# One chain of Newton steps for two layer norms in an attention pipeline

**Profile.** One profiled execution on the slowest core, in us unless ns is written; L12 is line 12 of the kernel. 1 busy time (PEld: TensorE's weight loads), 2 busy tenths in 40 slices (PEclk: granted clock), 3 DMA queues, 4 the chain that ended last, 5 costly groups with the idle time before them and its releaser, 6 DMA issues.

```text
span 2632.3 us, 57937 instructions
## 1 busy us (share of the span) xinstructions
PE 2253.0 (86%) x16599; PEld 2003.3 (76%) x16615; DVE 1896.3 (72%) x8701; ACT 1678.0 (64%) x5240; POOL 1141.1 (43%) x1185
## 2 busy tenths in 40 slices
PE   5998887766666699999999999999999999999564
PEld 4887755555554588888888899999989899889453
DVE  5887666544443588888888887787788888888522
ACT  4777643222222577777777788888878788778253
POOL 6544100788887212222222234444436654554343
PEclk9999899777777899999999999999999999999787
DMA  2332200344444410000000155555437653773387
GB/s 80 103 103 83 81 22 5 72 74 73 73 73 73 107 43 26 26 25 27 27 26 27 34 153 155 153 146 157 138 113 232 205 167 105 215 210 109 101 263 215
DMA packets 282604, 271.28 MB, mean 103 GB/s; under 512 B 32796, under 2 KB 232058, under 8 KB 282289
## 3 DMA queue, kind: packets, MB, share of 16 engines
q1 hardware_dynamic: 231600, 195.90, 26.5%
q0 software_dynamic: 46080, 61.16, 9.8%
q10 hardware_dynamic: 4608, 10.52, 1.3%
HBM read 182.69 MB, written 86.84 MB: 102 GB/s over the span
## 4 chain that ended last, share of the span: by engine, by line
PE 54%; DVE 19%; POOL 13%; issue 8%; DMA 3%; SPq 2%; ACT 1%; DVEq 0%; POOLq 0%; ACTq 0%
POOL hbuf L815 7%; PE bank L2082 6%; PE bank L2169 6%; PE bank L2155 5%; PE bank L2090 5%; PE bank L2122 4%; PE bank L2130 4%; POOL xe L807 3%; PE bank L2081 3%; PE bank L2102 3%; PE bank L2103 3%; PE bank L2104 3%; DVE pr_place L1566 2%; PE bank L1890 2%; DVE nmax L1548 2%
## 5 line engine op out<-in xcount | busy, mean ns | idle before, releaser
L855 POOL DMA_INDIRECT spread_rows<-kb,pos x256 | 249.2, 974 | 457.9 <-ACT pr_place L1068 322.5
L869 POOL DMA_INDIRECT zbuf<-pc,kb x232 | 232.9, 1004 | 267.2 <-DVE pc L1728 217.8
L1066 ACT ACTIVATE pr_place<-bank,nmax 128x128 f32<-128x128 f32 x512 | 188.4, 368 | 209.2 <-DVE nmax L1548 206.4
L2082 PE MATMUL bank<-xT,gT 128*128 128x256 f32 x1024 | 306.3, 381 | 0.0
L2090 PE MATMUL bank<-ident,pr_place 128*128 128x128 f32 x1536 | 255.1, 275 | 49.6 <-DVE pr_place L1566 49.1
L2090 PEld LDWEIGHTS bank<-ident,pr_place 128*128 128x128 f32 x1536 | 190.5, 141 | 134.7 <-DVE pr_place L1559 65.6
L1566 DVE COPY pr_place<-bank 128x384 f32<-128x384 f32 x512 | 280.1, 547 | 2.5 <-PE bank L2090 2.4
L2169 PE MATMUL bank<-wvo_part,x_part 128*128 128x512 f32 x768 | 268.0, 457 | 0.0
L1076 ACT ACTIVATE bank<-causal 128x384 f32<-128x384 f32 x512 | 253.3, 495 | 19.8 <-PE bank L2207 3.6
L1547 DVE TENSOR_REDUCE nmax<-bank 128x1 f32<-128x128 f32 x512 | 143.0, 279 | 165.9 <-PE bank L2082 162.3
L2155 PE MATMUL bank<-x_part,wqk_part 128*128 128x256 f32 x1536 | 245.4, 296 | 1.7 <-DVE x_part L1673 1.2
(11 more groups left out here) (335 smaller groups left out, 6179.7 us busy)
## 6 DMA issues: line engine op xcount, KB each, us to landing
pa<-bundle SPq DMA_DIRECT2D x186, 321.0 KB
wu_more<-bundle SPq DMA_DIRECT2D x62, 321.0 KB
junk<-zbuf SPq DMA_DIRECT2D x32, 512.0 KB
kb<-spread_rows SPq DMA_DIRECT2D x232, 65.0 KB
xrow<-xr SPq DMA_DIRECT2D x32, 320.0 KB, 2.4
hbuf<-h SPq DMA_DIRECT2D x32, 256.0 KB
hx<-hbuf SPq DMA_DIRECT2D x64, 128.0 KB
h3buf<-h SPq DMA_DIRECT2D x64, 128.0 KB
```

The costliest lines, as they stand in the source:

```text
L2082: pe.matmul(s2[:, P:3 * P], g[:, P:2 * P], xT3[:, p], start=False, stop=True, skip_group_check=True)\
```

**Old kernel.**

| what | value |
|---|---|
| time, median of 3 runs | 2631.87 us (2628.14 to 2633.26) |
| profiled execution's own time | 2633.97 us |
| its span | 2632.3 us |
| TensorE matmul busy | 2253.0 us, 86% |
| VectorE busy | 1896.3 us, 72% |
| ScalarE busy | 1678.0 us, 64% |
| TensorE and VectorE busy in 1100 to 1500 us | 380.23 and 354.95 of 400 us |
| TensorE and VectorE busy in 1500 to 2350 us | 834.26 and 705.27 of 850 us |

**Reference program.**

```python
def _layernorm(x, axis=-1, eps=1e-05):
    m = jnp.mean(x, axis=axis, keepdims=True)
    v = jnp.var(x, axis=axis, keepdims=True)
    return (x - m) / jnp.sqrt(v + eps)
...
h = h + _L1_attn_ref(_layernorm(h, axis=-1), L1_attn_Wq, L1_attn_Wk, L1_attn_Wv, L1_attn_Wo, L1_attn_bo)
h = h + _L1_ffn_ref(_layernorm(h, axis=-1), L1_ffn_gate_w, L1_ffn_gate_b, L1_ffn_w1, L1_ffn_b1, L1_ffn_w2, L1_ffn_b2)
```

**Change tried.** In rounds 1 to 30 the norm of sequence n + 2 (p = 0 of the next round) has its statistics in slot (0, 4) and no longer in (1, 0), and its twelve root instructions are dropped from (1, 1) to (1, 3). The gate's root in (0, 6) and (0, 7) works on six columns, four of the gate and two of that sequence. Its normalisation stays in (1, 3). The variances and roots of both norms now lie in one tile each. The other sequences keep their own chain.

```diff
+        mvs = sb("mvs", [P, TG + 2, 2])
+        roots6 = sb("roots6", [P, 3, TG + 2])
+        mv4, mv3 = mvs[:, 0:TG], mvs[:, TG:TG + 2]
+        r4, r3 = roots6[:, :, 0:TG], roots6[:, :, TG:TG + 2]
...
+            def with_gate(n):
+                return n % 2 == 0 and 4 <= n < NB
+
+            def prep_before(n):
+                return sum(3 if with_gate(m) else PREP for m in range(n))
...
-                n_ = prep_now["steps"] = Steps(dve, prep_step, PREP * n)
+                n_ = prep_now["steps"] = Steps(dve, prep_step, prep_before(n))
...
             def prep_norm(n, p):
-                prep_now["steps"].wait()
+                (gate_steps["now"] if with_gate(n) else prep_now["steps"]).wait()
...
             def gate_stats(g):
                 n_ = gate_steps["now"] = Steps(dve, d_step, gate_steps["per"] * g)
+                gate_steps["width"] = TG + 2 if with_gate(2 * g + 4) else TG
...
             def gate_root(k):
                 if k < ROOT:
-                    inv_sqrt(k, gate_steps["now"], mv4[:, :, 1], r4[:, 0], r4[:, 1], r4[:, 2])
+                    w = gate_steps["width"]
+                    inv_sqrt(k, gate_steps["now"], mvs[:, 0:w, 1], roots6[:, 0, 0:w], roots6[:, 1, 0:w], roots6[:, 2, 0:w])
...
-                        if h in (1, 2, 3) and not (last and p == 1):
+                        if h in (1, 2, 3) and not (last and p == 1) and not with_gate(n + 1):
                             root = [prep_root, 5 * (h - 1), 1, 1]
...
-                        if h == 0 and not (last and p == 1):
+                        if h == 0 and not (last and p == 1) and not with_gate(n + 1):
                             prep_stats(n + 1, 1 - p, i + p)
+                        if (p, h) == (0, 4) and with_gate(n + 2):
+                            prep_stats(n + 2, 0, i + 1)
```

More of the change, by code:

```diff
@@ L232, in lm_tower @@
         st3 = sb("st3", [P, 2, 6])
-        mv3 = sb("mv3", [P, 2, 2])
-        r3 = sb("r3", [P, 3, 2])
+        mvs = sb("mvs", [P, TG + 2, 2])
+        roots6 = sb("roots6", [P, 3, TG + 2])
+        mv4, mv3 = mvs[:, 0:TG], mvs[:, TG:TG + 2]
+        r4, r3 = roots6[:, :, 0:TG], roots6[:, :, TG:TG + 2]
         xn3 = sb("xn3", [P, 2, C])
@@ L258, in lm_tower @@
         st4 = sb("st4", [P, TG, 6])
-        mv4 = sb("mv4", [P, TG, 2])
-        r4 = sb("r4", [P, 3, TG])
         lg4 = sb("lg4", [P, TG, E1])
```

**Outcome.** The edit cost 0.75% of the run time.

| runs | before | after | ratio, 95% interval |
|---|---|---|---|
| first chip, 8 runs each | 2632.06 us (2628.14 to 2634.32) | 2651.13 us (2648.61 to 2653.08) | 1.0075 [1.0064, 1.0086] |
| another chip, 11 and 6 runs | 2636.81 us (2632.40 to 2640.66) | 2651.30 us (2647.97 to 2656.92) | 1.0062 [1.0049, 1.0076] |

A forecast was written before the change was run, and what follows sets the result against it. TensorE was taken as almost full (380 of 400 us busy), its remaining waits being for VectorE's copy L1566. The sum was 2632 + 13 (early rounds) + 4 (expert-unit rounds) = 2649 us, range 2634 to 2657 us.

The forecast's parts named there:

- the removed work is worth nothing: Slots 1 to 3 of every second sequence: dropping twelve Newton instructions only lengthens VectorE's idle time, 0.77 us, before scores.
- two more columns cost nothing: Shared Newton chain: two more columns cost about nothing, as instructions last 0.15 us at two and at four columns.
- the moved statistics cost 14 x 0.94 = 13 us in the early rounds: Slot (0, 4), fourteen rounds before expert units: 0.94 us of statistics reaches TensorE's 1.29 us wait in full, 13 us.
- the sixteen rounds with expert units cost 4 us, at most 6: Sixteen later rounds: VectorE's 0.57 us idle swallows part, 0.37 us remains; at most 6 us, 4 if some have slack.
- the transfer which fills hx, the input of the moved statistics, cannot bite: The moved transfer costs nothing, because hx is filled a whole sequence ahead.
- The strongest way to the other side: VectorE's total work sets rounds: 1.1 us back in each of fourteen early rounds, 2617 us; faster by over 0.2%: 0.10.

**Why the prediction was right in its sum, and where its working was not.**

The main cause of the loss is the slot into which the statistics of every second sequence's norm were moved. VectorE spends 0.86 us on them there, in a stretch where it has no idle time until it releases TensorE, and a typical round ahead of the expert units (an early round) grew from 42.77 to 43.66 us. Moved there alone, without any shared Newton chain, they took the kernel from 2636.81 to 2653.86 us, beside 2651.30 us for the full change on the same chip; moved one slot earlier, with the shared chain in, they left it at 2635.48 against 2635.68 us. The forecast was a loss of 17 us, 13 us in the early rounds and 4 us in the later ones; the full change lost 19.1 and 14.5 us on two chips.

**That the removed work is worth nothing: held to within 3.4 us.** The prediction said that the twelve Newton instructions lie ahead of a wait for scores and that taking them out lengthens this idle time only. Dropped alone they changed the time by 3.4 us (2635.68 to 2632.29 us), a little beyond the noise, and in the fourteen rounds ahead of the expert units by 0.4 us in all. In the trace after the change the slots that they left show 2.73 us of idle time where there had been 1.59 us, and the next wait for scores is 0.77 us in both.

**That two more columns cost nothing: held.** In one early round the instructions of the chain last 0.15 to 0.17 us at six columns after the change, and 0.14 to 0.17 us, one of them 0.21 us, at two and four columns before it. The full change and the move without the shared chain also cost the same on one chip. The Trainium skill (VectorE: DVE Perf Modes, section on the TRN2 errata) gives a measured fixed part of about 150 cycles at 0.96 GHz for an operation of VectorE, which is an estimate of 0.16 us; the trace agrees.

**That the moved statistics cost 14 x 0.94 = 13 us in the early rounds: held in size.** The two traces of the full change show 12.5 and 12.7 us there. The form was another than forecast. The prediction had all of it arrive at the old wait of TensorE, 1.29 us, for VectorE's copy in slot (0, 6). That wait stayed at 1.30 us. In the full change TensorE is stopped one slot sooner, for 0.69 us, because the statistics stand ahead of the addition that frees its bank. From 1100 to 1500 us the two waits and TensorE's busy time give, as an estimate, 2.7 instead of 2.1 us of waiting and 41.0 instead of 40.7 us of work in each round of 43.66 and 42.77 us, which together are the 0.89 us. With the statistics behind the addition the wait of 0.69 us is gone, the old one is 1.65 us, and the kernel still takes 2650.91 us against 2635.68 us: the stretch of VectorE work ends at the same copy, and the delay is met at one place or the other.

**That the sixteen rounds with expert units cost 4 us, at most 6: met in the mean, but not as it was worked out.** The prediction had 0.57 us of VectorE's idle time swallow a part of the 0.94 us and the other 0.37 us, or 0.25 us in the mean, be lost in every round. The five traces with the statistics in slot (0, 4) show only 0.3 to 0.7 us in rounds 15 to 21 together, at most 0.1 us a round. Over all sixteen rounds these traces are 2 to 7 us longer than the kernel before, 4.0 us in the mean, where the two kernels that lose nothing, the one with the statistics a slot earlier and the one with the twelve instructions dropped, are 0.1 us longer. That the mean is the forecast 4 us is luck: nearly all of it comes in rounds 22 to 30, where executions of one kernel differ by 4 to 6 us and where nothing here shows what it is made of. The step that failed, for rounds 15 to 21, is that only the 0.57 us of marked idle time would swallow the delay. There was a second, hidden reserve. These are rows of such a round before the change, of slot (0, 5), from VectorE, TensorE and GpSimd (POOL):

```profile
1707.04 0.49 PE L2090 MATMUL bank<-ident,pr_place 128*128 128x128 f32 x3
...
1707.41 0.97 POOL L869 DMA_INDIRECT zbuf<-pc,kb  x1 [1.98 <-DVE pc L1728]
...
1707.97 0.53 DVE L1559 TENSOR_SCALAR pr_place<-pr_place,rinv 128x256 f32<-128x256 f32 x1
1708.42 0.54 DVE L1566 COPY pr_place<-bank 128x384 f32<-128x384 f32 x1
```

and the same place after it:

```profile
1718.15 0.49 PE L2100 MATMUL bank<-ident,pr_place 128*128 128x128 f32 x3
...
1719.29 0.34 DVE L1565 TENSOR_SCALAR pr_place<-pr_place,rinv 128x256 f32<-128x256 f32 x1
...
1719.40 1.08 POOL L869 DMA_INDIRECT zbuf<-pc,kb  x1 [2.85 <-DVE pc L1736]
...
1719.55 0.55 DVE L1572 COPY pr_place<-bank 128x384 f32<-128x384 f32 x1
```

The scaling of the probabilities lasted 0.53 us before and 0.34 us after, with the same operands, and rounds 16 to 21 all show this (0.53 to 0.55 us against 0.34 to 0.35 us). Before the change it starts 0.56 us into an instruction of GpSimd and ends 0.12 us after that instruction's end. After the change it starts 0.11 us ahead of the same instruction and has its usual length. So the 0.19 us are most likely time in which VectorE was held up by GpSimd, counted as duration; that the two stand together is shown, that one holds up the other is argued. Together with the 0.57 us they take in 0.76 of the 0.86 us, which leaves 0.1 us a round, and the copy starts 1.40 us after TensorE's turning instead of 1.38 us.

**That the transfer which fills hx, the input of the moved statistics, cannot bite: held.** After the change no round has VectorE waiting for hx; the one wait of this kind, 13.9 us ahead of the first round, was 15.6 us before.

**The strongest way to the other side,** total work of VectorE as the bound, at 2617 us, is refuted by the kernel with the twelve instructions dropped, which took 2632.29 us against 2635.68 us of the kernel before on the same chip, and in the fourteen early rounds 0.4 us less where about 15 us had been its price.

**What to carry to other kernels.**

In a loop of slots that is bound now by one engine and now by another, price the place and not the amount: look up, for the slots that work leaves and for the slots that it enters, whether the engine has idle time before its next hand-over. Busy time fell by 18.9 us here and the kernel lost 15 to 19 us; the same statistics put one slot earlier, where VectorE had 0.77 us of idle time, cost nothing (2635.48 against 2635.68 us). The Trainium skill (Perfetto Trace Analysis, section "Optimization Strategies") advises to speed up the engines that block the critical path when TensorE waits; the traces here agree, as TensorE's waits before the change were for VectorE (19.8 us from 1100 to 1500 us), and they show VectorE on that path in some slots only.

**What the runs showed of the hardware.**

Waits can hide in durations. The scaling of 128x256 elements on VectorE is recorded at 0.34 us where it stands alone. In the trace before the change 51 of these scalings started 0.29 to 0.67 us into GpSimd's indirect DMA instruction (L869) and took 0.44 us or more, with no idle time marked; 37 of the 51 ended 0.11 or 0.12 us after that instruction did. Another 40 started 0.01 to 0.51 us into it and were not longer, so running beside it is not enough by itself. The scaling of 128x128 elements took 0.42 us instead of 0.28 us beside GpSimd's addition (L863), ending 0.09 us after it. Where statistics put in ahead moved a scaling out of GpSimd's way, the surplus vanished and took in 0.14 to 0.19 us of the 0.86 us. No run here removed the GpSimd instructions, so the cause is read from the times alone.

So an instruction that is longer than its own kind usually is can hold slack that no idle time shows, and the other engines' rows at that moment say what it may have been held by.
